# Last network written out tile by tile, its input quantisation moved ahead, and the second attention's weight products moved into the first attention's tail

**Profiler page.** The page is one execution under the profiler, slowest core; times in us unless marked ns, Lnnn a source line. Parts: engine busy times, 40 slices in busy tenths (PEclk is TensorE's granted clock), DMA queues, the critical chain, the costliest instruction groups (busy, mean ns, idle before and its releaser), DMA issues.

```text
span 557.7 us, 9833 instructions
## 1 busy us (share of the span) xinstructions
PE 473.2 (85%) x3261; PEld 316.0 (57%) x3268; DVE 361.8 (65%) x1107; ACT 270.8 (49%) x678; POOL 152.2 (27%) x225
## 2 busy tenths in 40 slices
PE   3797899988658999999988699999999976977784
PEld 2464566665317644775546476766767744745453
DVE  4799999999639920222684666465465387479972
ACT  2487788977314512332114456366266355254652
POOL 0000000011150002903567544243243244123211
PEclk9999999999868999999989799999999999999898
DMA  8990000000140232992327300000000000000000
GB/s 215 313 192 23 1 3 1 2 1 2 45 112 2 47 135 69 273 268 89 87 64 90 36 0 2 1 1 1 1 2 1 1 1 1 1 1 19 18 11 28
DMA packets 28369, 30.14 MB, mean 54 GB/s; under 512 B 4673, under 2 KB 26402, under 8 KB 28066
## 3 DMA queue, kind: packets, MB, share of 16 engines
q1 hardware_dynamic: 25554, 24.74, 16.1%
q0 software_dynamic: 1536, 4.20, 4.3%
q10 hardware_dynamic: 1232, 0.60, 0.4%
HBM read 26.38 MB, written 3.15 MB: 53 GB/s over the span
## 4 chain that ended last, share of the span: by engine, by line
PE 58%; DVE 21%; issue 8%; POOL 6%; ACT 5%; DMA 1%; ACTq 0%; DVEq 0%; POOLq 0%
PE bank L763 5%; PE bank L867 5%; PE bank L845 4%; PE bank L818 4%; PE bank L857 4%; PE bank L833 4%; POOL arena L1898 4%; DVE work L1415 3%; PE bank L777 3%; PE bank L588 3%; PE bank L935 3%; PE bank L599 2%; DVE work L1422 2%; PE bank L795 2%; PE bank L608 2%
## 5 line engine op out<-in xcount | busy, mean ns | idle before, releaser
L1202 ACT ACTIVATE work<-bank,nmx 128x256 f32<-128x256 f32 x128 | 58.9, 472 | 57.5 <-DVE nmx L1666 57.4
L1909 POOL TENSOR_SCALAR work<-work,R 128x256 f32<-128x256 f32 x128 | 60.9, 492 | 61.3 <-DVE R L1678 61.2
L1415 DVE CUSTOM_DVE_ANT_0 work<-bank,Nw 128x256 f32<-128x256 f32 x128 | 46.5, 420 | 7.5 <-PE bank L574 7.4
L1666 DVE TENSOR_REDUCE nmx<-bank 128x2 f32<-128x512 f32 x64 | 41.1, 685 | 11.5 <-PE bank L845 11.4
L845 PE MATMUL bank<-work 64*128 64x256 f32 x256 | 42.5, 412 | 3.1 <-ACT work L1202 3.0
L857 PE MATMUL bank<-halves,kvb 128*64 128x256 f32 x256 | 35.8, 398 | 9.0 <-DVE halves L1657 9.0
L1898 POOL DMA_INDIRECT arena<-eout,idx x32 | 31.8, 995 | 30.8 <-DMA eout<-work 21.5
L1058 ACT ACTIVATE bank<-bank 128x512 f32<-128x512 f32 x64 | 34.9, 595 | 9.4 <-PE bank L574 9.4
L833 PE MATMUL bank<-ident,work 128*128 128x128 f32 x256 | 34.7, 280 | 4.7 <-POOL work L1909 4.6
L588 PE MATMUL bank<-ident,work 128*128 128x128 f32 x256 | 35.9, 285 | 0.9 <-ACT work L1065 0.9
L1065 ACT ACTIVATE work<-bank 128x512 f32<-128x512 f32 x64 | 35.0, 601 | 3.4 <-PE bank L588 3.4
(11 more groups left out here) (219 smaller groups left out, 939.7 us busy)
## 6 DMA issues: line engine op xcount, KB each, us to landing
work<-in_wg SPq DMA_DIRECT2D x16, 176.0 KB, 3.6
work<-in_wu SPq DMA_DIRECT2D x16, 176.0 KB, 4.2
work<-in_wd SPq DMA_DIRECT2D x16, 176.0 KB
arena<-in_wq SPq DMA_DIRECT2D x1, 2048.0 KB, 10.9
arena<-in_woT SPq DMA_DIRECT2D x1, 2048.0 KB, 18.4
eout<-work SPq DMA_DIRECT2D x16, 128.0 KB, 3.3
arena<-in_kcqT SPq DMA_DIRECT2D x1, 1536.0 KB, 20.4
arena<-in_w13T SPq DMA_DIRECT2D x1, 1408.0 KB, 8.2
```

What stands on the lines that cost most here:

```text
L1202: act.activation(E2[:, j % 2, t, h, :], bank[h][:, t * S:(t + 1) * S], ACT.Exp, bias=nmx[:, j % 2, h, t:t + 1], accum_out=S2[:, j % 2, h, ...
L1415: dve.tensor_tensor_reduce(L[:, i % 4, t, :], bank[XB[i % 4]][:, t * S:(t + 1) * S], maskN[:, g, t, :], 1.0, -3.4e38, ALU.add, ALU.max, M[ ...
L1909: pool.tensor_scalar(E2[:, j % 2, t, h, :], E2[:, j % 2, t, h, :], R2[:, j % 2, h, t:t + 1], 1.0, ALU.mult, ALU.mult).then_inc(en2_ready, 1)
```

**Timings so far.**

| | us |
|---|---|
| median of 3 runs | 561.38 (559.6 to 561.58) |
| the profiled execution | 559.47 |
| its span | 557.7 |
| PE busy | 473.2 (85%) |
| DVE busy | 361.8 (65%) |
| ACT busy | 270.8 (49%) |
| POOL busy | 152.2 (27%) |

**Task.**

```python
x = x + _L0_xattn_ref(ctx_512, _layernorm(x), ...)
x = x + _L0_ffn_ref(_layernorm(x), ...)
x = x + _L1_xattn_ref(_layernorm(x), ctx_512, ...)
x = x + _L1_ffn_ref(_layernorm(x), w13, w2, norm_w)

def _L1_xattn_ref(hidden_q, kv_c, Wq, w_kc_q, w_kc_kv, W_qr, W_kr, Wo):
    q_big = einsum('bshk,hkq->bshq', (hidden_q @ Wq.T).reshape(b, s, H, K), w_kc_q)
    q_r = einsum('bshq,hqr->bhsr', q_big, W_qr);  k_r = einsum('bld,hdr->bhlr', kv_rope, W_kr)
    attn = softmax(einsum('bhsr,bhlr->bhsl', q_r, k_r))
    ctx_lat = einsum('bhsd,hkd->bshk', attn @ kv_rope, w_kc_kv);  out = ctx_lat @ Wo.T

def _L1_ffn_ref(x, w13, w2, norm_w):
    quant = lambda x: clip(round(x * s), -128, 127) / s      # s = 127 / max|x| of the row
    x1, x3 = split(quant(x) @ w13.T)                         # 2 x 704 columns
    gated = relu(x1)**2 * x3
    inner = gated * rsqrt(mean(gated**2) + eps) * norm_w
    out = quant(inner) @ w2.T
```

**Change tried.** Two parts of the kernel change.

**The weight products.** What stood behind the logits is called inside the first attention's steps: `weight_products` (was L691) at s = 35, `product_transposes` (L711) at s = 36, `second_products` (L720) at s = 38, with ACT's copies at s = 36, 37 and 39. The transposes go to banks 0 to 3, the second products to banks 0 and 1. Transposes of dT and all later products stay behind the rank products.

**The quantised network.** The loop is gone, and each tile is called with a constant. The block is called in rounds 3 to 8 for tiles 0 to 5, and for tiles 6 and 7 within the network; statistics of batch 2 move from round 5 to round 4. q1, q1T, yt and the scalars have a place for each tile, `gated`, `weighed`, `tmp2` and `r2` two; the copy into `fnow` is gone. `ff_in` is split: relu's half and the last third bank first, the other 512 columns behind the back transposes, and `ff_gate` takes its halves in the other order. On DVE the second quantisation comes ahead of the next tile's gate. POOL's product by the norm's weights stays on POOL. ACT's copy of a tile's transposed inputs (`ff_in_evac`) now stands behind the next square, and `ff_back_transposes` waits for it, since both use one bank.

```diff
@@ tensor
+            def weight_products():
+                pe.wait_ge(ld_attn, 16 * 6)
+                pe.wait_ge(masked, 2 * HEADS)
+                pe.wait_ge(e_done, HEADS)
...
+            def second_products():
+                for q in range(2):
+                    pe.wait_ge(c_evac, 2 * q + 2)
...
+                if s == PAIRS + 3:
+                    weight_products()
+                if s == PAIRS + 4:
+                    product_transposes()
+                if s == PAIRS + 6:
+                    second_products()
...
-            ff_in(1, 1)
...
-            ff_in_transposes(2, 0)
-            ff_back_transposes(0, 0)
-            ff_in(2, 0)
-            ff_in_transposes(3, 1)
-
+            ff_in_first(1)
+            ff_in_second(1)
             pe.wait_ge(x3_ready, B + 1)
...
-            with pe.Fori(1, B - 1) as b:
-                for t in range(TB):
-                    ff_back_transposes(b * TB + (t - 1), 1 - t)
-                    ff_in(b * TB + (t + 1), 1 - t)
-                    ff_out(b * TB + (t - 1), 1 - t)
-                    ff_in_transposes(b * TB + (t + 2), t)
...
+            for n in range(NT):
+                if n + 2 < NT:
+                    ff_in_first(n + 2)
+                ff_back_transposes(n)
+                if n + 2 < NT:
+                    ff_in_second(n + 2)
+                ff_out(n)
+                if n + 5 < NT:
+                    ff_in_transposes(n + 5, n + 1)
@@ scalar
+                if s == PAIRS + 4:
+                    for q in range(4):
+                        act.wait_ge(cT_mm, q + 1)
...
+            for n in range(-2, NT):
+                if n >= 0:
+                    ff_back_evac(n)
+                if n + 2 < NT:
+                    ff_relu(n + 2)
+                if 0 <= n + 1 < NT:
+                    ff_integers(n + 1)
+                if n + 2 < NT:
+                    ff_square(n + 2)
+                if n >= 0 and n + 5 < NT:
+                    ff_in_evac(n + 5)
@@ vector
-                if j in (2, 3, 5):
-                    b = (2, 3, 5).index(j)
-                    layernorm_stats(b, base, f_veps, keep_at=b)
+                if j in (2, 3, 4):
+                    layernorm_stats(j - 2, base, f_veps, keep_at=j - 2)
...
-                if j == 4:
-                    ff_first(0, 0, base)
-                    ff_first_integers(0, 0, base, first=True)
-                if j == 6:
-                    ff_first(0, 1, base)
-                    ff_first_integers(1, 1, base, first=True)
...
+                if 3 <= j <= 8:
+                    ff_first(j - 3, base)
+            for n in range(-2, NT + 1):
+                if 0 <= n + 1 < NT:
+                    ff_mean(n + 1)
+                    ff_largest(n + 1, base)
+                if n == -1:
+                    att_add(B - 1)
+                    dve.wait_ge(x3_ready, B + 1)
+                    layernorm_stats(B - 1, base, f_veps, keep_at=B - 1)
+                if n >= 1:
+                    ff_result(n - 1)
+                if 0 <= n + 1 < NT:
+                    ff_second(n + 1, base)
+                if n in (0, 1):
+                    ff_first(6 + n, base)
+                if n + 2 < NT:
+                    ff_gate(n + 2, base)
@@ gpsimd
+            for n in range(1, NT):
                 ff_weigh(n)
+                root(n + 1, f_ms, f_rms, msq[:, n:n + 1], rms[:, n:n + 1])
```

414 lines of the change are left out of this document (164 added, 250 removed).

**Outcome.** Change in run time: -0.81%.

| | before | after |
|---|---|---|
| median, side by side, us | 560.62 (6 runs, 559.6 to 562.67) | 556.0 (6 runs, 554.63 to 557.47) |
| ratio, 95% interval | | 0.9919 [0.9897, 0.9941] |
| the profiled execution, us | 559.47 | 556.21 |
| its span, us | 557.7 | 554.4 |

A forecast was written before the change was run, and what follows sets the result against it. PE's list after the rank products and DVE in the quantised network were taken as bounds; -4.9 (weight products) + 0.7 (network: +9.2 - 8.5) = -4.2 us, giving 557.2 us against the 561.38 median, range 552.8 to 563.

The forecast's parts named there:

- Logits: Between first attention and experts: logits start 3.05 us later but take about 3.4 us instead of 6.05, at full clock.
- The rank products: Behind the logits: logit transposes end 0.45 us late, so the rank products end at 173.3 instead of 172.84.
- The term of 1.3 us for the low clock: Products behind the rank products begin at the lower clock after PE's new idle stretch: 1.3 us, bounds 0 and 3.67.
- part A: Moved weight products: dispatch products start at 186.2 instead of 191.06, -4.9 us, bounds -6.2 and -2.5.
- The tail: Last batch of the second attention: four more input-quantisation blocks on DVE, 1.9 to 2.6 us each by round, +9.2 us.
- rival 1: Rounds 3 to 8, last batch: blocks stretched 1.3 us each beside POOL, adding 7.8; sum +3.6, 565 us; chance 0.13.
- The network: Quantised network, first input-product weight load to the end: 72.2 us instead of 80.75, -8.5 us.
- Tile 1's gate: In the network: ends 16.0 us behind the first input-product weight load, formerly 17.4.
- the low end: Network gate interval without a block: 6.3 us, since PE needs 6.4 per tile in the long run; otherwise 6.8.
- Last gate to end: End of the network: 14.2 us instead of 14.0, with a result in between.
- The long waits of PE for ACT's list: Last network: forecast wrong if PE waits over 1 us per tile for ACT's in-order list.
- 2: Network: PE becomes the bound and meets low clock, no difference; B +4.4, sum -0.5, 560.9 us; chance 0.29.

The follow-up runs named there:

- the halves: Weight products moved alone in the kernel before: ratio 0.9964; changed kernel with the weight products put back behind the logits: ratio 0.9988.
- the filler: Changed kernel plus 42 unread identity transposes on PE behind the logit transposes, ahead of the wait for the selection: 553.32 us, ratio 0.985 to the kernel before.
- the network alone: Changed kernel with the weight products put back behind the logits: 561.33 us, ratio 0.9988 to the kernel before.
- the doubled blocks: Changed kernel with the blocks of rounds 5 and 7 of the second attention's last batch done twice: 561.44 us beside 557.13.
- the tail's fillers: Changed kernel plus 18, 28 and 10 identity transposes ahead of the context products of rounds 7, 8 and 9 of the last batch: 553.51 us, ratio 0.9858.
- the idle blocks: Changed kernel with quantisation blocks re-placed: two in the tail, two before the first gate, one before the last addition, three in the network: 550.57 us, ratio 0.9816.

**Why the prediction was right, point by point.**

The total was right (-4.2 against -4.6, 557.2 us against 556.0, and -3.2 by the medians when measured again), and the direction of the split too: the profiles put the gain in b, and nothing measurable comes from the second part. That the total agrees to 0.4 us is in part luck. Within the two parts, terms were off by 1 to 2 us both ways, and of two profiles of the changed kernel one has -6.0 in b and +2.8 in the network part (c to e), the other -4.4 and +0.6. And the run times of the halves, -2.0 and -0.7 by their ratios, don't confirm the sizes -4.9 and +0.7.

**Logits.** Forecast 3.05 us later, 3.4 long; they came 2.5 later (14.0 instead of 11.5 behind the last row sums) and took 3.61, clock 1.00 as taken. The rank products, forecast 0.45 late, stand 23.8 us behind the last row sums as before, so that term was nothing.

**Behind the rank products.** The term of 1.3 us for the low clock measured 0.7 in the first profile and 2.3 in the second (12.23 and 13.84 for 11.5). Its bounds of 0 and 3.67 held, but the second is the usual case by the table, so the term was some 1 us short. The Trainium skill, "TensorE: Matmul & The Clock Gate", Part 1, says that idling brings the throttled state back; the trace agrees here (clock 0.50 in 170 to 174, most of it idle), and the filler takes the cost away. In all, b gave -6.0 and -4.4: the 4.9 of part A lies between.

**The tail.** Forecast +9.2 for four blocks; measured +9.9 and +10.8 in the two profiles and +10.8 in the network alone. The price of a block was right (2.50 us from 458.11 to 460.61, and the doubled blocks). The term that was left out is the clock: PE idles more in rounds 3 to 9, the last context products run at 0.50 and the first input products partly so; with the tail's fillers c is +9.0.

**Blocks beside POOL.** In round 5 the block is stretched by 0.33 us (0.52 and 0.45 us for the scaling and the rounding, which take 0.35 and 0.29 in the network), and not by the 1.3 of rival 1; rounds 3 to 7 all have 2.50 or 2.51 us, and round 8, in which POOL normalises nothing, has 2.20. The prediction read this wrong in the rows before: it saw no stretch in the second block there, but at 467.19 and 467.74 the same two operations take 0.52 and 0.45 us, so its 2.5 us had the 0.33 in it already. As forecast, no DVE operation of the network is stretched any more. The Trainium skill, "GPSIMD Engine Reference", "Key points", speaks of contention between POOL and VectorE; the trace agrees by these lengths, at a quarter of what the rival needed.

**The network.** Forecast -8.5, measured -7.1 in the first profile, -10.2 in the second and -9.1 in the network alone (d and e). Tile 1's gate, forecast 16.0 behind the first weight load, stood at 16.9 and 16.8, and 16.0 with the tail's filler: that term's error was low clock. The intervals behind it sum to 41.1 instead of 42.0; two of them are 6.12, under the 6.3 that I called the low end, since there DVE sets the pace and waits for nothing of PE; only the last two, 6.3, are PE's own pace (its rows of input products stand 6.31 apart there, without a wait between). Last gate to end, forecast 14.2: 12.7 to 15.6 with the clock. The long waits of PE for ACT's list that I had named as a danger came (2.25 and 1.59 us, rows 506.94 and 515.27), but in the tiles in which DVE carries a block and sets the pace, and cost nothing: 7.9 and 8.3 against 8.2 and 8.6.

**The rivals.** 2 had the right mechanism, low clock behind waits, at the wrong place: it struck in the tail and at the end more than between PE and DVE. What the prediction did not see is how much was to be had there: a filler at either gap made the kernel 0.6 to 0.9% faster, of which the profiles place a quarter to some half.

**What to carry to other kernels.**

When products leave PE's list, ask what they kept running: price the gap that they leave at both clocks, and if the engine has nothing else, try to let it turn over on a bank that isn't in use; ahead of the logits that gained nothing measurable, ahead of the rank products and in the tail it did. Work of the engine that sets the pace costs its own length wherever it is put among other paced work; only that engine's idle stretches hide it, so list those first. And read a stretch from several profiles of the same code before a term of a microsecond is believed.

**What the runs showed of the hardware.**

- Over the runs of one kernel the time follows the mean granted clock: the kernel before took 558.1 to 559.6 us in its eight runs at 0.969 beside the first four experiments, and 564.3 to 564.6 in the three at 0.950.
- One gap can leave the clock at 1.00 in one execution and at 0.50 in another: 2.91 us of idle ahead of the same output products of the same program (4.11 us at 542.12 in the first profile of the changed kernel, 2.23 at 546.68 in the second), and likewise 2.54 us at 459.47 of the kernel before and 2.46 at 454.02 of the idle blocks.
- Useless transposes that add 4.8 us of PE work to a wait of 5.15 us made the kernel faster by 0.7 to 0.9%; in the profile 1.0 to 2.6 us of that lie where they were put.
- One block takes 2.50 us beside POOL's normalisations and 2.20 without (rounds 7 and 8 of the changed kernel).
